# Low parts of the attention probabilities on GpSimd: one instruction per key tile in place of one per pair of tiles

**Profiler page.** One profiled execution on the slowest core, in us unless ns is written; L12 is line 12 of the kernel. 1 busy time (PEld: TensorE's weight loads), 2 busy tenths in 40 slices (PEclk: granted clock), 3 DMA queues, 4 the chain that ended last, 5 costly groups with the idle time before them and its releaser, 6 DMA issues.

```text
span 500.6 us, 14531 instructions; the slowest of 8 cores (498.8 to 500.6 us)
## 1 busy us (share of the span) xinstructions
PE 465.7 (93%) x5337; PEld 281.7 (56%) x5337; DVE 329.5 (66%) x602; ACT 386.0 (77%) x721; POOL 303.3 (61%) x170
## 2 busy tenths in 40 slices
PE   6999999999899999899949899999999999999997
PEld 3354675557655666556525345755567555665663
DVE  2888695887678857736575876956754778573043
ACT  3957789888888997995638577887988889979830
POOL 7545578457755787674014565685478657878820
PEclk9999999999999999999988999999999999999999
DMA  7910140010000400100000101200100002000003
GB/s 169 313 25 5 37 131 3 22 24 2 2 4 23 126 2 3 66 2 3 1 1 1 43 1 23 64 3 4 38 4 3 3 22 65 3 3 3 1 22 148
DMA packets 10692, 17.76 MB, mean 35 GB/s; under 512 B 1408, under 2 KB 5504, under 8 KB 10624
## 3 DMA queue, kind: packets, MB, share of 16 engines
q1 hardware_dynamic: 10624, 16.83, 12.0%
HBM read 10.50 MB, written 2.10 MB: 25 GB/s over the span
## 4 chain that ended last, share of the span: by engine, by line
PE 72%; ACT 11%; issue 7%; DVE 5%; POOL 2%; DMA 2%; POOLq 0%; SPq 0%; ACTq 0%; DVEq 0%
PE g_bank L645 17%; PE s_bank L715 9%; PE s_bank L716 8%; PE m_bank L663 6%; PE o_bank L734 5%; PE o_bank L735 5%; PE o_bank L736 5%; ACT p_f L1018 4%; ACT p_hi L1019 4%; PE g_bank L670 3%; PE o_bank L663 2%; PE g_bank L769 2%; PE s_bank L670 2%; PE o_bank L769 2%; POOL p_lo L555 2%
## 5 line engine op out<-in xcount | busy, mean ns | idle before, releaser
L555 POOL TENSOR_TENSOR p_lo<-p_f,p_hi 128x1024 f16<-128x1024 f32 x126 | 269.7, 2144 | 127.8 <-ACT p_hi L1019 127.4
L1018 ACT ACTIVATE p_f<-s_bank 128x512 f32<-128x512 f32 x256 | 154.5, 604 | 51.5 <-PE s_bank L716 47.8
L1019 ACT ACTIVATE p_hi<-s_bank 128x512 f16<-128x512 f32 x256 | 154.7, 604 | 0.0
L1144 DVE TENSOR_REDUCE maxes<-m_bank 128x1 f32<-128x512 f32 x182 | 122.5, 686 | 34.6 <-PE m_bank L663 33.5
L715 PE MATMUL s_bank<-q_a,k_a 128*128 128x512 f16 x256 | 97.0, 379 | 10.9 <-ACT p_hi L1019 7.9
L734 PE MATMUL o_bank<-v,p_hi 128*128 128x65 f16 x960 | 99.2, 194 | 1.8 <-DVE o_pair L1165 0.8
L735 PE MATMUL o_bank<-v,p_hi 128*128 128x64 f16 x960 | 99.4, 193 | 0.0
L736 PE MATMUL o_bank<-v,p_lo 128*128 128x65 f16 x960 | 99.0, 193 | 0.0
L716 PE MATMUL s_bank<-q_b,k_b 128*128 128x512 f16 x256 | 96.8, 378 | 0.0
L734 PEld LDWEIGHTS o_bank<-v,p_hi 128*128 128x128 f16 x960 | 88.5, 97 | 11.7 <-issue 4.4
L735 PEld LDWEIGHTS o_bank<-v,p_hi 128*128 128x128 f16 x960 | 88.0, 99 | 7.2
(11 more groups left out here) (231 smaller groups left out, 746.8 us busy)
## 6 DMA issues: line engine op xcount, KB each, us to landing
w_in<-w_qkv SPq DMA_DIRECT2D x5, 768.0 KB, 7.5
x_f<-x SPq DMA_DIRECT2D x8, 256.0 KB, 8.2
proj_in<-w_proj SPq DMA_DIRECT2D x4, 512.0 KB, 5.5
k_b<-k_a SPq DMA_DIRECT2D x16, 128.0 KB, 2.3
q_a<-q_a SPq DMA_DIRECT2D x16, 128.0 KB, 2.3
out<-y SPq DMA_DIRECT2D x8, 256.0 KB, 2.1
y<-w_qkv SPq DMA_DIRECT2D x2, 768.0 KB, 11.2
w_in<-w_qkv SPq DMA_DIRECT2D x4, 192.0 KB, 6.2
```

The lines of the kernel that those rows point to most:

```text
L555: pool.tensor_tensor(p_lo[:, u % 2, mt:mt + 2, :], p_f32[:, j % RING, :].rearrange("p (t n) -> p t n", t=2), p_hi[:, u % 2, mt:mt + 2, :], ...
L1018: act.activation(p_f32[:, j % RING, half_cols(T % 2)], s[:, :], ACT.Exp, scale=EXP_SCALE)
L1019: act.activation(p_hi[:, u % 2, T % MT, :], s[:, :], ACT.Exp, scale=EXP_SCALE).then_inc(p_made, 1)
L1144: dve.tensor_reduce(maxes[:, h, mh, nt:nt + 1], m[:, :], AX.X, ALU.max).then_inc(max_read, 1)
```

**Starting point.**

- measured, median of 3 runs: 502.47 us (502.44 to 503.21)
- the profiled execution, its own time: 502.12 us
- its span, slowest core: 500.6 us (cores 498.8 to 500.6)
- busy share PE / ScalarE / VectorE / GpSimd: 93% / 77% / 66% / 61%
- chain that ended last: PE / ACT / issue / DVE / POOL: 72% / 11% / 7% / 5% / 2%

**Reference program.**

```python
# layer 0 (layer 1: h = group_norm(x) first, biases, no norm behind)
qkv = einsum('oc,bcn->bon', w_qkv, x.reshape(B, C, N)).reshape(B, 3, nh, hd, N)
q, k, v = qkv[:, 0], qkv[:, 1], qkv[:, 2]
attn = softmax(einsum('bhdn,bhdm->bhnm', q, k) * hd ** -0.5, axis=-1)
out = einsum('bhnm,bhdm->bhdn', attn, v).reshape(B, C, N)
out = einsum('oc,bcn->bon', w_proj, out)
x = group_norm(out) * gamma + beta + x
```

**Change tried.** GpSimd makes the low part of one tile (128 by 512) with each instruction, as soon as ScalarE has made that tile, where it made those of two (128 by 1024) once the second was there. The count p_rest therefore runs by tiles: the weighted sum waits for eight of them where it waited for four pairs, the last sum of a layer waits for each tile, and ScalarE waits, ahead of every tile and not only of the even ones, until the tile eight places before has been read out of the ring. The 126 tiles that GpSimd has in a layer stay the same.

```diff
--- before.py
+++ after.py
@@ -407,7 +407,7 @@
 
             return qkv_bias[rows, column:column + 1] if L else no_bias[rows, :]
 
-        POOL_RESTS = ATT // 2 - 1
+        POOL_RESTS = ATT - 2
 
         def x_split(L, k, nh):
 
@@ -549,12 +549,11 @@
                 pool.engine_nop().then_inc(const_ready, 1)
 
             def low_parts(L):
-                for j in range(POOL_RESTS):
-                    u, mt = (2 * j) // MT, (2 * j) % MT
-                    pool.wait_ge(p_made, L * ATT + 2 * j + 2)
-                    pool.tensor_tensor(p_lo[:, u % 2, mt:mt + 2, :],
-                                       p_f32[:, j % RING, :].rearrange("p (t n) -> p t n", t=2),
-                                       p_hi[:, u % 2, mt:mt + 2, :], ALU.subtract).then_inc(p_rest, 1)
+                for T in range(POOL_RESTS):
+                    u, mt = T // MT, T % MT
+                    pool.wait_ge(p_made, L * ATT + T + 1)
+                    pool.tensor_tensor(p_lo[:, u % 2, mt, :], p_f32[:, T // 2 % RING, half_cols(T % 2)],
+                                       p_hi[:, u % 2, mt, :], ALU.subtract).then_inc(p_rest, 1)
 
             def open_layer(L):
 
@@ -721,7 +720,7 @@
                 p, h, buf = u // 4, (u // 2) % 2, u % 2
                 st, o, U = p % 2, sums_bank(u), L * UNITS + u
                 if q == 0:
-                    pe.wait_ge(p_rest, L * POOL_RESTS + (MT // 2) * (u + 1))
+                    pe.wait_ge(p_rest, L * POOL_RESTS + MT * (u + 1))
                     if u:
                         pe.wait_ge(o_read, U)
                     if u == 0:
@@ -746,8 +745,8 @@
                     pe.wait_ge(max_read, MAX_INDEX[("shift", L, p, 1, 0)] + 1)
                 if mt >= MT - 2:
                     pe.wait_ge(p_rest_last, 2 * L + mt - (MT - 2) + 1)
-                elif mt % 2 == 0:
-                    pe.wait_ge(p_rest, L * POOL_RESTS + (MT // 2) * u + mt // 2 + 1)
+                else:
+                    pe.wait_ge(p_rest, L * POOL_RESTS + MT * u + mt + 1)
                 for q in range(QT):
                     c, first, last = q * (HALF + 1), mt == 0 and q == 0, mt == MT - 1 and q == QT - 1
                     hi, lo = p_hi[:, buf, mt, q * P:(q + 1) * P], p_lo[:, buf, mt, q * P:(q + 1) * P]
@@ -1013,8 +1012,8 @@
                 act.wait_ge(s_made, G + 1)
                 if T % MT == 0 and U >= 2:
                     act.wait_ge(o_made, U - 1)
-                if T % 2 == 0 and j >= RING:
-                    act.wait_ge(p_rest, L * POOL_RESTS + j - RING + 1)
+                if j >= RING:
+                    act.wait_ge(p_rest, L * POOL_RESTS + T - 2 * RING + 1)
                 act.activation(p_f32[:, j % RING, half_cols(T % 2)], s[:, :], ACT.Exp, scale=EXP_SCALE)
                 act.activation(p_hi[:, u % 2, T % MT, :], s[:, :], ACT.Exp, scale=EXP_SCALE).then_inc(p_made, 1)
 
```

**Outcome.** Change in run time: -0.85%.

| | before | after |
|---|---|---|
| measured, median (the disturbed run of each left out) | 502.47 us | 498.69 us |
| ratio after to before, 95% interval | | 0.9915 [0.9896, 0.9934] |
| the profiled execution, its own time | 502.12 us | 498.79 us |
| its span, slowest core (all cores) | 500.6 us (498.8 to 500.6) | 497.1 us (493.5 to 497.1) |
| busy share PE / ScalarE / VectorE / GpSimd | 93 / 77 / 66 / 61% | 93 / 78 / 65 / 66% |

The change is faster by 0.85%, 4.3 us by the ratio (0.0085 times 502.5; 3.3 to 5.2 us by its interval, 3.8 us by the medians), where 1.5 us were forecast. Lines behind the edit stand one number lower after it (L754 for L755).

What follows compares the result with a forecast made beforehand. TensorE was taken to set the time. Savings of 0.84 us (layer 1's end), 0.37 (layer 0's end) and 0.3 (shorter VectorE holds) sum to 1.5 us, giving 500.9 us, range 499.0 to 502.8.

Steps and rivals of the forecast that it cites:

- TensorE sets the time and GpSimd has time to spare: Through most of both layers: TensorE bounds the time, and GpSimd follows ScalarE, its 126 instructions idle 127.8 us before starting.
- 21 were forecast: GpSimd's low parts: two tiles of 512 columns take 2.31 us for 2.14, some 21 us more in all.
- that nobody waits for: Through most of both layers, the added GpSimd time, some 21 us, comes out of its idle time.
- the 0.3 us for VectorE's holds: VectorE beside GpSimd, as at layer 0's end (2.12 us on 4 columns): holds about halve, freeing 0.3 us of TensorE time.
- The ends of the layers: Last pair of each layer: releasing its first tile earlier removes TensorE's waits, 0.84 us in layer 1, 0.37 in layer 0.
- The sum of 1.5 us: Whole kernel: 0.84 and 0.37 us at the layers' ends plus 0.3 us from shorter holds.
- The rival that was named, more GpSimd time holding VectorE longer: Middle of the layers: maxima and evictions late to TensorE, 2.5 us new waits against 1.2 saved, 503.8 us; slower 0.11.

**Why the prediction had the way right and the size wrong.**

The main cause of the measured 4.3 us (ratio 0.9915): about 2.7 us are VectorE instructions that last longer while a GpSimd instruction runs (they are held), and that the shorter GpSimd instructions hold for a shorter time; 1.5 us are the earlier release of the last single tiles at the ends of the two layers; 0.4 us at two starts of units (where the weighted sum of eight tiles begins) were not isolated. These are sums over the places at which the traces of before and after part, 4.6 us together.

- **That TensorE sets the time and GpSimd has time to spare held.** GpSimd took 293.8 us for 269.7, 24 us more where 21 were forecast, and its idle time before the low parts went from 127.8 to 100.7 us. ScalarE's waits for the low parts rose from 2.0 to 8.4 us, but no place of 0.2 us or more shows TensorE slower for it. The sentence that the change costs GpSimd time "that nobody waits for" was wrong about the time before, in a way that the share of busy time and the list of waits hide. That list gives GpSimd's low parts only 2.0 us of ScalarE's time and 1.9 us of TensorE's; VectorE's instructions simply last longer beside GpSimd's, and TensorE then waits for VectorE.

- **The step that failed is the 0.3 us for VectorE's holds.** The prediction saw one, a sum on 4 columns of 2.12 us at layer 0's end, said that holds should about halve, and priced them all at 0.3 us, a figure that it did not work out. They are worth 2.67 us: 1.00 ahead of score tile 59, 1.20 ahead of tile 78 and 0.47 ahead of tile 127, all in layer 0. The trace of before had the price in it: the low part of a weight, 0.56 us when free, ranged up to 2.48 us, and behind two of the long ones TensorE sat idle for 0.84 and 0.82 us with VectorE as the releaser. With GpSimd and its waits as before, and only VectorE's instruction on the weights replaced by one that GpSimd doesn't hold (a reduction that copies the weight in place of making its low part, 540 to 553 ns on 384 columns, all of them), the kernel took 0.9955 of its time, 2.3 us less, and the gain stood at tiles 59 and 78 alone, with 1.00 and 1.20 us. In the kernel after the change the same replacement moved these two places by nothing. So for these 2.2 us the hold is shown to be the cause. That the 0.47 us ahead of tile 127 are a hold too rests on their coming back with five pairs of layer 0 split and all waits left by pair, and on the sums on 4 columns there: two in a row of 2.12 and 1.99 us before, three of 1.14, 1.01 and 1.02 us after. Without the earlier release they were lost again at the layer's end (+0.53 us with the five pairs split).

- **The ends of the layers were right in kind and a little small.** Forecast were 0.84 us in layer 1 and 0.37 in layer 0, the waits that the trace gave to GpSimd; measured were 1.00 and 0.54. With nothing but the last pair of each layer made tile by tile, the ends gave the same 1.00 and 0.54. The difference is 0.16 us each time, because the idle time is counted from the end of the matmul ahead, 0.19 us after its start, while these matmuls otherwise start 0.03 us apart: from start to start TensorE lost 1.00 us (1.03 less 0.03) and 0.54 us. The sum of 1.5 us also left out 0.40 us at two starts of units in layer 1. They came in every kernel that made all of layer 1 tile by tile, but no run isolated them, and the trace of before shows next to no idle time there. Two waits for the low parts that it does show at starts of units, 0.7 us together, gave nothing when they went, since TensorE then waited for ScalarE.

- **The rival that was named, more GpSimd time holding VectorE longer, went the other way.** There are twice as many GpSimd instructions and 24 us more of them, but no hold was longer than one GpSimd instruction, 1.16 us where it was 2.13: the longest low part of a weight took 2.48 us before and 1.43 us after on 384 columns. VectorE's time on the low parts of the weights, beyond 0.56 us (384 columns) or 0.69 us (512) each, fell from 13.1 to 10.5 us a core. That is a fifth, where the prediction had said about half; the two that stood on TensorE's path fell far more, from 2.27 and 2.48 to 0.96 and 0.79 us. That these two came off so well depends on where they now fall beside GpSimd's instructions, and does not follow from halving alone. The Trainium skill, page SBUF — State Buffer, section Who interferes with whom, says that a VectorE instruction with two SBUF inputs contends with a GpSimd instruction that reads SBUF. Of the port pair that the two share, the section SBUF: two separate sides of the same page of the Trainium skill says that whichever starts first has it for its whole instruction while the other fully blocks. The trace nearly agrees: an instruction of 0.56 us that began 60 ns behind one of GpSimd's took 2.48 us, 1.92 us more, where 2.07 us of GpSimd's instruction were left.

- **Neither half of the change would have paid alone.** With the halves but with waits and signals by pair, the kernel was slower by 0.4% [0.24, 0.57]: the three places of the holds gave 2.4 us, but the ends lost 1.11 and 0.64 us, where two halves with a VectorE instruction between them took 2.71 us for 2.13 (in layer 0 the 0.47 us gained ahead of tile 127 were lost there as well), and seven starts of units lost 1.55 us. With the last pairs alone by tile the ends gave their 1.54 us and the ratio was 1.0004 [0.9994, 1.0014], since the earlier instruction held a VectorE sum for 1.01 us and cost 0.81 us ahead of tile 127. With five pairs split in layer 0, 2.4 us came at the three places and 2.01 were lost ahead of tile 62, where another low part of a weight slid behind a whole pair: each gain moves what follows, and while there are long GpSimd instructions the next VectorE instruction can be caught by one. With all by tile but those five pairs whole, the gain was lost entirely (1.0006 [0.9995, 1.0017]), though 0.63 us of that were a wait of TensorE for a transfer and no hold. Which few of the 126 pairs decide over the time is not to be told from averages.

- **What stays open.** The places sum to 4.6 us where the ratio gives 4.3, in the kernel with halves and waits by pair to +0.9 where it gives +2.0 [1.2, 2.9], and in the one with the last pairs alone by tile to -0.5 where it gives +0.2 [-0.3, +0.7]; the start and the turn between the layers differ by 1 to 2 us between cores, and what of the rest belongs to them wasn't separated.

**What to carry to other kernels.**

When an instruction has a range of durations (0.56 to 2.48 us for one shape), look in the timeline for what ran beside the long ones, and price each on the path by the wait behind it, not by its mean. An engine with much idle time can still set the time of another by the length of its single instructions. Where one holds the other, as here, two remedies worked: short instructions with waits as fine as they are, or a form of the other engine's instruction that isn't held. Splitting only where holds were seen was not enough, since the order of arrival shifted with every gain. A wait's price is best read from start to start in a chain of pipelined matmuls (1.00 us, where the idle time said 0.84), and a wait that goes is a gain only if no other one ends right behind it.

**What the runs showed of the hardware that was not expected.**

What VectorE's instruction reads, and which operation it is, decided here whether it was held. In the trace of before (ns: min/median/max):

```profile
L1102 DVE SCALAR_TENSOR_TENSOR w_lo<-w_in,w_hi x24: 535/562/2477, 4.1 to 328.1; 128x384 f16<-128x384 f32 x24
L1114 DVE TENSOR_TENSOR v<-g_bank,v x14: 675/681/692, 33.5 to 448.6; 128x512 f16<-128x512 f32 x14
L1109 DVE SCALAR_TENSOR_TENSOR k_a<-g_bank,no_bias,k_a x14: 743/745/756, 18.3 to 162.8; 64x512 f16<-64x512 f32 x14
L1215 DVE TENSOR_REDUCE x_sums<-x_f x4: 1210/1210/1211, 209.9 to 220.8; 128x1 f32<-128x1024 f32 x4
```

The first reads two tensors in SBUF and ranges up to 2477 ns. The next two do the same kind of subtraction with one input in PSUM (g_bank) and keep their time within 17 ns, beside GpSimd or not, as does the reduction of one SBUF tensor, L1215. One input in SBUF is not enough to be free, though: the multiplication of one tensor by a constant, put in place of the first line's, which took as little as 336 ns on 384 columns (0.88 ns a column), was held up to 2275 ns, while a reduction that copies the same 384 columns took 540 to 553 ns in all 24 places. The Trainium skill, page SBUF — State Buffer, section Who interferes with whom, lists tensor_scalar among the operations that can enter a two-port mode and so contend, and says that tensor_reduce never does on trn2; both agree with these numbers.

A GpSimd subtraction of 512 columns took 1158 ns (median) against 2130 for 1024: halving an instruction here costs 93 ns a piece, against 1.3 and 1.7 us by which the two low parts of weights on TensorE's path became shorter.
